# Scores six steps ahead, maxima turned one step sooner: the first attention of a two-layer decoder

**Trace summary.** The page is one execution under the profiler, slowest core; times in us unless marked ns, Lnnn a source line. Parts: engine busy times, 40 slices in busy tenths (PEclk is TensorE's granted clock), DMA queues, the critical chain, the costliest instruction groups (busy, mean ns, idle before and its releaser), DMA issues.

```text
span 911.3 us, 14768 instructions
## 1 busy us (share of the span) xinstructions
PE 860.9 (94%) x4976; PEld 581.8 (64%) x4976; DVE 573.9 (63%) x1936; ACT 411.8 (45%) x1031; POOL 136.3 (15%) x189
## 2 busy tenths in 40 slices
PE   5799989898899999999999999999999999999996
PEld 4454545455467777877877877886666666774553
DVE  4589797987755444544445455115988888456675
ACT  2366565745331444444444444003787778222221
POOL 1000112111003910000000000110444433110001
PEclk9899999998999999999999999999999999999997
DMA  9500000000030010010010000003000000000000
GB/s 332 206 2 2 1 2 1 1 1 25 0 128 1 18 36 18 17 35 17 17 35 17 17 17 0 1 1 116 1 1 0 0 0 0 1 1 1 12 13 23
DMA packets 8639, 25.44 MB, mean 28 GB/s; under 512 B 1841, under 2 KB 4273, under 8 KB 7697
## 3 DMA queue, kind: packets, MB, share of 16 engines
q1 hardware_dynamic: 8592, 24.83, 7.7%
HBM read 23.78 MB, written 1.05 MB: 27 GB/s over the span
## 4 chain that ended last, share of the span: by engine, by line
PE 79%; DVE 15%; issue 2%; ACT 2%; DMA 1%; SPq 0%; POOL 0%; DVEq 0%; POOLq 0%; ACTq 0%
PE bank L1215 12%; PE bank L1699 8%; PE bank L1221 6%; PE bank L1265 6%; PE bank L1441 5%; PE bank L558 5%; DVE rope_t L770 4%; PE bank L1514 3%; PE bank L1498 3%; PE bank L1141 3%; PE bank L1253 3%; PE bank L1507 3%; PE bank L1239 3%; PE bank L1428 2%; PE bank L1245 2%
## 5 line engine op out<-in xcount | busy, mean ns | idle before, releaser
L1215 PE MATMUL bank<-xT,wD 128*128 128x512 f32 x256 | 120.1, 593 | 1.1 <-ACT att L1312 1.1
L770 DVE TENSOR_REDUCE rope_t<-bank 128x2 f32<-128x512 f32 x128 | 83.3, 685 | 30.9 <-PE bank L550 30.6
L725 ACT ACTIVATE att<-bank 128x1024 f32<-128x1024 f32 x64 | 65.5, 1024 | 68.0 <-PE bank L558 68.0
L1379 DVE COPY big<-bank 128x256 f32 (+1 forms) x64 | 27.2, 425 | 103.3 <-PE bank L1254 103.2
L1319 ACT ACTIVATE E<-E,nmax 128x128 f32<-128x128 f32 (+1 forms) x128 | 57.1, 447 | 77.5 <-DVE nmax L1362 77.5
L298 POOL TENSOR_SCALAR vareps<-mv 128x1 f32<-128x1 f32 x32 | 8.8, 274 | 475.9 <-DVE mv L278 387.2
L1699 PE MATMUL bank<-big,xT 128*128 128x512 f32 x160 | 72.6, 596 | 0.0
L1215 PEld LDWEIGHTS bank<-xT,wD 128*128 128x128 f32 x256 | 46.2, 190 | 34.4 <-issue 31.6
L1441 PE MATMUL bank<-keys,att 128*128 128x256 f32 x256 | 66.0, 380 | 0.0
L1335 ACT COPY PT<-bank 128x384 f32<-128x384 f32 x64 | 30.5, 477 | 78.2 <-PE bank L1245 78.2
L558 PE MATMUL bank<-E,PT 32*128 32x256 f32 x352 | 51.9, 410 | 12.9 <-DVE rope_t L770 6.0
(11 more groups left out here) (243 smaller groups left out, 1863.7 us busy)
## 6 DMA issues: line engine op xcount, KB each, us to landing
wD<-in_wD SPq DMA_DIRECT2D x16, 384.0 KB, 3.0
big<-in_wF SPq DMA_DIRECT2D x1, 2560.0 KB, 9.3
big<-in_woE SPq DMA_DIRECT2D x1, 2048.0 KB, 16.3
woD<-in_woD SPq DMA_DIRECT2D x1, 2048.0 KB, 9.0
xT<-in_xT SPq DMA_DIRECT2D x1, 1024.0 KB, 4.9
keys<-in_wqk SPq DMA_DIRECT2D x1, 1024.0 KB, 6.9
woD<-in_ctxtok SPq DMA_DIRECT2D x2, 512.0 KB, 9.2
big<-in_ctxT SPq DMA_DIRECT2D x1, 1024.0 KB, 9.7
```

Source lines behind the costliest of these rows:

```text
L725: act.activation(et(r, kt)[:, pair * 1024:(pair + 1) * 1024], bank2[2][:, :], ACT.Exp).then_inc(S["a_ex"], 1)
L770: dve.tensor_reduce(mpad[r % 2][qt].rearrange("p (i d) -> p i d", d=HD0)[:, 2 * m:2 * m + 2, 0], bank[s_bank(n, jj)].rearrange("p (i n) -> ...
L1215: ins = pe.matmul(bk[:, :], wD[par][:, c % 2, k, :], xT[:, k, (c // 2) * 512:(c // 2) * 512 + 512], start=(k == 0), stop=(k == KD - 1))
```

**Starting point.**

| | before |
|---|---|
| median of 3 runs | 912.92 us |
| the profiled execution: its own time, its span | 913.09 us, 911.3 us |
| PE busy | 860.9 us (94%) |
| VectorE (DVE) busy | 573.9 us (63%) |
| ScalarE (ACT) busy | 411.8 us (45%) |
| L770, row maxima on VectorE | x128, 83.3 us, 685 ns each |
| L725, exponentials on ScalarE | x64, 65.5 us, 1024 ns each |
| L558, shifted products on PE (one of its groups) | x352, 51.9 us, idle before 12.9 us |
| L550, scores on PE (one of its groups) | x352, 49.6 us, idle before 2.1 us |

**Task.**

```python
def _L0_attn_ref(x, q1_w, k1_w, q2_w, k2_w, v_w, o_w, lambda_param):
    B, S, _ = x.shape                      # 4, 256
    q1 = _heads(x @ q1_w.T, B, S)          # 16 heads of 16
    k1 = _heads(x @ k1_w.T, B, S)
    q2 = _heads(x @ q2_w.T, B, S)
    k2 = _heads(x @ k2_w.T, B, S)
    v = _heads(x @ v_w.T, B, S)
    scale = jnp.sqrt(jnp.float32(HEAD_DIM))
    attn1 = jax.nn.softmax(jnp.einsum('bhqd,bhkd->bhqk', q1, k1) / scale, axis=-1)
    attn2 = jax.nn.softmax(jnp.einsum('bhqd,bhkd->bhqk', q2, k2) / scale, axis=-1)
    lam = lambda_param.reshape(1, NUM_HEADS, 1, 1)
    out = jnp.einsum('bhqk,bhkd->bhqd', attn1 - lam * attn2, v)
    out = out.transpose(0, 2, 1, 3).reshape(B, S, D_MODEL)
    return out @ o_w.T
...
x = _layernorm(x + _L0_attn_ref(x, ...), axis=-1)
x = _layernorm(x + _L0_xattn_ref(x, ctx_2048), axis=-1)
...
```

**Change tried.** LEAD goes from 5 to 6, so the loop's step t issues the scores of step t + 6, and one more step of scores is issued ahead of the loop. The turn of the next round's maxima moves from step k = 3 to step k = 2 on TensorE, behind the output product there. VectorE's `augment` stays in step 3 and now stands in front of both halves of that step's maxima; it stood between them.

```diff
--- before.py
+++ after.py
@@ -485,7 +485,7 @@
 
         ROUNDS = NGRP * BATCH
         STEPS = 4 * ROUNDS
-        LEAD = 5
+        LEAD = 6
 
         def a_loop(eng, body):
 
@@ -596,6 +596,14 @@
             values(0, 0)
             values(1, 0)
 
+            def score_alone(n):
+
+                score_wait(n)
+                for w in range(2):
+                    for jj in range(2):
+                        ins = score_mm(n, jj, w)
+                ins.then_inc(S["a_s"], 2)
+
             def scores(n):
 
                 for i in (n, n + 1):
@@ -613,14 +621,11 @@
             values(0, 1)
             values(1, 1)
             scores(2)
-            score_wait(4)
-            for w in range(2):
-                for jj in range(2):
-                    ins = score_mm(4, jj, w)
-            ins.then_inc(S["a_s"], 2)
+            score_alone(4)
             pe.wait_ge(S["a_init"], 2)
             pe.wait_ge(S["a_vs"], 4)
             shift_turn(0)
+            score_alone(5)
 
             for t in range(STEPS):
                 r, k = t // 4, t % 4
@@ -639,11 +644,12 @@
                                 last_s.then_inc(S["a_s"], 1)
                 if k < 2 and r + 2 < ROUNDS:
                     project(r + 2, k)
-                if k == 2 and r >= 1:
-                    output(r - 1, 1)
-                if k == 3:
+                if k == 2:
+                    if r >= 1:
+                        output(r - 1, 1)
                     if r + 1 < ROUNDS:
                         shift_turn(r + 1)
+                if k == 3:
                     output(r, 0)
                 if t == 4:
                     quant_w_pe(pe, 0)
@@ -806,18 +812,18 @@
                 dve.transpose(oT[:, g * TOK + b * SEQ:g * TOK + (b + 1) * SEQ], rope_t[:, 1280:1536]).then_inc(S["a_ot"], 1)
 
             dve.wait_ge(S["a_init"], 1)
-            for n in range(LEAD - 1):
+            for n in range(GRP):
                 row_max(n)
+            half_max(GRP, 0)
             augment(0)
+            half_max(GRP, 1)
             row_max(LEAD - 1)
             for t in range(STEPS):
                 r, k = t // 4, t % 4
-                if t + LEAD < STEPS:
-                    half_max(t + LEAD, 0)
                 if k == 3 and r + 1 < ROUNDS:
                     augment(r + 1)
                 if t + LEAD < STEPS:
-                    half_max(t + LEAD, 1)
+                    row_max(t + LEAD)
                 if k == 0 and r >= 2:
                     sums(r - 2)
                 if k == 1 and r >= 2:
```

**Forecast.** PE was taken as nearly full, paced by its own work and the exponentials. 9.5 us of key waits, less 4.5 for the augmentation, 0.5 for maxima and 0.5 at the loop's start, gave +4.0: 917 us, between 911 and 921.

**After the run.** The edit cost 14.0% of the run time.

The changed kernel takes 1044.23 us, the median of 4 runs, against 912.29 us for the kernel before beside it: a ratio of 1.1396, 95% interval 1.1276 to 1.1515. It is about 132 us slower, far outside the predicted range. Its runs lie far apart, from 1029.39 to 1085.27 us, and their granted clock over the span goes with them: 0.923 in the run of 1029.39 us, 0.908 in those of 1044 us, 0.883 in a fifth execution of 1067.80 us, 0.869 in the one of 1085.27 us. The profiled execution is that slowest one, so its trace shows more of the slowing than the median holds.

The account below looks back on a forecast made before the run.

Parts of the forecast that it names:

- a new wait against one saved: In the loop: PE's added wait for keys, 9.5 us, against the removed waits for the augmentation, 4.5 us.
- only move: In the loop's steps: scores, turn and maxima change place, no work is taken away; no cost was counted for this.
- its one rival: Whole kernel: VectorE is the real limit and its backlog absorbs the new gap; about 906 us, chance of faster 0.10.
- The new wait for the keys of the round two ahead: Step 2 of 14 rounds: PE begins about 1.0 us later, after ScalarE evacuates the keys; 9.5 us in all.
- nine whole gaps: Step 2 of rounds with keys: 9 uncovered gaps of about 1.0 us, plus about half a microsecond for the rest.
- The waits for the augmentation: PE between 50 and 200 us: a whole step of head start removes these waits, 4.5 us.
- The waits for the row maxima: PE between 50 and 200 us: most of 5.4 us stays, about 0.5 us is swallowed by the new gaps.

**Why the prediction was wrong.**

The prediction was 917 us, between 911 and 921, and the kernel took 1044.23. The direction was right, the cause and the size were not: what was foreseen, a new wait against one saved, makes about 7 of the 132 us, so most of the slowing came in the forecast direction by luck.

**The main cause.** Going from five to six steps of lead changed which heads' scores share a step with the shifted products. The kernel packs four matmuls of 32 rows into the array side by side: two shifted ones of the step's pair of heads and two scores of the step LEAD ahead. The pair alternates with the step, so an odd lead gives four different strips of rows and an even one gives the same two strips twice. The block of a step went from 1.14 to 2.09 us at the full clock. With only the order of the pairs in the scores turned round, which sets the strips apart again, the changed kernel took 918.64 us in place of 1044.23. The same turning put on the kernel before, which makes its strips shared, took it from 912.02 to 963.40 us.

The Trainium skill describes this use of the array in TensorE: Matmul & The Clock Gate, Part 3: Packing small matmuls — row/col tiling: small matmuls that are placed on different tiles of the array run at once. The trace agrees, with four starts within 0.02 us on four strips and half that pace on two.

**The clock.** The shared strips put on the kernel before cost 51.4 us, about 7 of it by a half clock that lasted longer at the start of the loop. Most of the rest of the 132 us is TensorE's clock at 1.2 GHz in place of 2.4 over much of the first attention (granted clock 0.50 in each stretch from 50 to 150 us, 1.00 before the change), which stretches a block further to 3.9 us. It takes two things together: the shared strips, and a pause that the longer lead brings, since in one step of a round TensorE now stands until ScalarE has evacuated the keys of the round two ahead. Shared strips without that pause kept the full clock once it had risen (963.40 us). The pause with strips apart, 13.6 us in all, kept it too (918.64 us). Both together, put on the kernel before with one added wait and none of the rest of the change, took 1060.25 us, 96.9 us more for 14.2 us of pauses (81 to 107 us in its four runs). A useless matmul put into the pause of the changed kernel made it faster, 975.01 us, though it not only fills the pause but is also more work on all rows. In the trace of the changed kernel both falls inside the loop come right behind a pause of 1.31 us; with the strips shared and the wait added to the kernel before, one pause of 1.27 us at the full clock brought a fall and another did not. As an estimate from the rows, with TensorE taken as the limit throughout, the half clock adds the span times the missing share of the clock: in the runs of 1044 us 1042.3 x 0.092 = 96 us, against 12 us before (911.3 x 0.013), so 84 of the 132 us, and 48 for the rest (the runs give nearly the same: 51.4 - 7.4 = 44 for the shared strips at the full clock and 6.6 for the change with strips apart, together 51). That each run spends a different time at half clock is why they spread from 1029 to 1085 us.

The Trainium skill describes such a case in TensorE: Matmul & The Clock Gate, A second HAM failure mode: psum-queue depth-cycling, where short idle times between groups of matmuls make the clock go down and up. Here the trace agrees, with its pauses of 1.31 us and a clock that fell twice behind them, but only for the blocks that had lost their packing.

**The step that failed** is the one by which the scores, the turn and the maxima "only move" and so add nothing: it put the change of the block of a step, 1.14 us long, at zero without a reason. The block became 2.09 us, 3.9 us at half clock. What moved was which matmuls stand beside each other, and the length of the block depends on that. The timeline of before showed four matmuls starting together, and the code gave their rows as a function of n % 2; putting LEAD = 6 into that was all that was missing. The prediction also named no way to a time above its range: its one rival was a faster kernel. The clock was not considered at all, although the kernel before enters its loop at half clock (0.50 from 32 to 36 us) and has to bring it up there (at about 37 us; the changed kernel did so only at 171).

**What held, and what only in part.** With the strips apart the other terms can be read alone. The new wait for the keys of the round two ahead, which ScalarE evacuates only after the exponential, was rightly seen, and so were its nine whole gaps; but it was put at about 1.0 us each and 9.5 us in all, and it is 1.3 us each and 13.6 us in 11 waits from 45 us on (14.9 us in 12 over the whole loop). The waits for the augmentation, 4.5 us, vanished as said. The waits for the row maxima were to shrink by 0.5 us and grew by 1.9 (7.6 us; 5.7 us before the change), and those for the exponential fell by 1.9 (2.3 to 0.4 us). Together 13.6 - 4.5 + 1.9 - 1.9 = 9.1 us, against 8.2 between the two profiled spans (919.5 and 911.3). As for the earlier turn, with the turn and the augmentation put back the kernel took 921.53 us, against 918.64 with them moved (strips apart in both), so this part brings about 2.9 us. With the strips apart the change costs 918.64 - 912.02 = 6.6 us, against 4.0 predicted. So the lead of six is a small loss (0.8%) even without the collision, because the waits for the keys (13.6 us) cost more than the head start of the augmentation gives (4.5 us).

**What stays open.** Why four matmuls abreast carry the clock over a pause of 1.3 us, and two abreast don't, was measured only as far as these runs show it, and so was why one pause of 1.27 us on shared strips brought a fall and another did not. Nor was it tried how short the pause would have to be with shared strips, or what a filling on few rows would do. What lets the clock rise is open too: at two of its three rises in the changed kernel, and at the only one with strips shared and no pause (about 61 us), PE had just done or was doing a few extra transposes on 128 rows, but the same at 62.5 us in the changed kernel brought no rise.

**What to carry to other kernels.**

Where two streams of small matmuls are interleaved to share the array, the distance between the streams is part of the packing: before changing it, write out the rows that each matmul of one block will use, and look in the trace whether they start together. In a kernel whose engine PE has narrow matmuls, price a new wait not by its length alone: ask whether the granted clock is held by what PE does around it, since 14 us of waits cost 81 to 107 us here. Where a wait can't be avoided, a useless matmul in it can be cheaper than the pause (975.01 us against 1044.23 here).

**What the runs showed of the hardware.**

- The pace of a block follows the strips it uses: 16 instructions of 32 rows and 256 columns in 1.14 us on four strips, in 2.09 us on two, at a granted clock of 1.00.
- Pauses of mostly 1.3 us (9.9 + 3.7 us in 11 waits) left the clock at 1.00 where four strips were in use; where two were, such pauses (14.0 us in 12) went with a clock of 0.50 over most of the loop.
- On two strips at the full clock, three pauses of 1.27 to 1.31 us were followed by a fall within 1.4 us, and one of 1.27 us was not.
- Once up, the clock stayed up on two strips for as long as PE had no such pause (1.00 from 100 to 250 us), though the array was only half used in the blocks.
- Adding 14 matmuls, 28 instructions, in the pauses took 69.2 us off the time (1044.23 to 975.01 us).
